# Gate and v of a pair of sequences in one block of row tiles, upper tile's terms first

## The chip, the cores and the metric

One core of a Trainium2 chip runs the whole kernel. The metric is device time in microseconds; a lower one is better.

## The reference

The input x has shape (1, 512, 384, 64): S = 512 sequences of N = 384 positions with 64 channels. It is normalised by groups (32 groups of two channels) and goes through a block of pair-weighted averaging with 8 heads of 32 channels:

```python
zn = layer_norm(z, gamma_z, beta_z)                 # z: (1, 384, 384, 128)
logits = einsum('bqkz,zh->bhqk', zn, w_z) + b_z + INF * (mask - 1)
w = softmax(logits, axis=-1)                        # (1, 8, 384, 384)
mn = layer_norm(group_norm(x), gamma_m, beta_m)
v = (mn @ w_v + b_v).reshape(B, S, N, 8, 32)
o = einsum('bhqk,bskhc->bsqhc', w, v)
g = sigmoid(mn @ w_g + b_g).reshape(B, S, N, 8, 32)
out = x + (o * g).reshape(B, S, N, 256) @ w_o + b_o
```

## The kernel before, in words

The first stage, some 400 us, makes the softmax weights from z (`wth`, and their low parts `wtl`, which lie in `reg_w`) and the statistics of the group norm. The second stage, the rest, works through the 256 pairs of sequences; the change touches only this stage. Products are taken in float16 with an operand split into a high and a low part, so that each product is three matmuls, its three terms: high by high, high by low, low by high (`TERMS` for gate and v: `(0, wvg_hi), (0, wvg_lo), (1, wvg_hi)`, where 0 and 1 are the high and the low part of the turned x).

Each engine has its own program, a loop over steps q written out for 8 pairs; `step(q)` issues work for several pairs, in an order written by hand. Engines meet through semaphores that count upwards (`x_pe`, `v_pe`, `g_pe`, `o_pe`, `p_pe` count what TensorE has done; `xt_sb`, `vh_sb`, `vl_sb`, `g_sb`, `gated_sb`, `ghi_sb`, `glo_sb`, `fin_sb` what ScalarE and VectorE have done). On TensorE step q holds:

- `average(c, a)` (L1047): weights by v for sequence c = 2q or 2q + 1, heads 4a to 4a + 3. Nine groups of four matmuls of 384 columns, each four on four column tiles of 32 columns (form 128\*32). Output goes to `ps_o[c % 2]`.
- `turn_x(q + 2)` (L1065): 24 transposes (form 128\*32) of the normalised x of a pair to `ps_xt`. They bring channels to the partitions: one sequence of the pair to partitions 0 to 63, the other to 64 to 127. ScalarE copies them to `xt` in `reg_a` (L668).
- `project(k, part)` (L1081): v of pair k = q + 2. The two sequences sit in two row tiles of the array, of 64 rows each (`HALVES`, form 64\*128), and write different PSUM banks. Part 0 has two blocks of 128 positions, part 1 the third; each block is three terms for two row tiles, six matmuls of 256 columns. ScalarE copies the result to the high part of v (`v_hi`, L649), VectorE subtracts for the low part (`v_lo`, L906).
- `gate_of(g, a)` (L1091): half a of the gate of pair g = q + 1. Six matmuls of 384 columns in the same two row tiles. ScalarE takes the sigmoid (L640).
- `output(q - 1)` (L1104 to L1106): 36 matmuls of 64 columns (form 128\*128). VectorE adds the result to the residual in `reg_o` (L930).

Between average and output, VectorE multiplies the average by the gate (`gated`, L912), ScalarE copies the high part (`gated_hi`, L654) and VectorE subtracts for the low part (`gated_lo`, L917). VectorE also takes the sums of the layer norm of groups of four pairs (L863 for the mean, L867 for the variance), which GpSimd applies.

In the loops of `project` and `gate_of` the term is the outer loop and the row tile the inner one:

```python
for n, (l, w) in enumerate(TERMS):
    for r, rows in enumerate(HALVES):
        last = mm(ps_g[:, r, 0:N], w[rows, D + a * P:D + (a + 1) * P], xt[rows, g % PERIOD, l, :],
                  start=n == 0, stop=n == 2)
```

PSUM is four double banks: `ps_o[0]`, `ps_o[1]`, `ps_g` (which the transposes share, through `ps_xt`) and `ps_v` (which output shares, in the columns behind v).

Of the kernel before, what the change touches and what calls it, by code (L numbers as in the profile page):

```python
# [30 lines left out]
F16 = mybir.dt.float16  # L31
# [16 lines left out]
LEAD = 2  # L48
AFTER = 2
RAW = 4  # L50


def pair_weighted(nc, x, z, mask, gamma_m, beta_m, gamma_z, beta_z, w_z, b_z, w_v, b_v, w_g, b_g, w_o, b_o, out):
# [29 lines left out]
    with ExitStack() as ctx:  # L83
# [199 lines left out]
        def ln_group(it, q, early, shift):  # L283

            for m in early:
                if isinstance(it, int) and PERIOD * it + q == early[m]:
                    return m
            m, r = divmod(q + shift, PAIRS)
            known = r == 0 and m > len(early)
            return m if known and (not isinstance(it, int) or 2 * it + m < NG) else None  # L290
# [257 lines left out]
        def _(act):  # L548
# [85 lines left out]
            def step(it, q):  # L634

                def sigmoid(g, a):
                    wait(act, g_pe, it, 2 * PERIOD, 2 * g + a + 1)
                    if a == 0:
                        wait(act, gated_sb, it, 2 * PERIOD, 2 * g - 2)
                    act.activation(gate[:, g % 2, :, a, :], ps_g[:, :, 0:N], ACT.Sigmoid, scale=wback[:, 1:2])\  # L640
                       .then_inc(g_sb, 1)

                def v_hi(k, part):
                    wait(act, v_pe, it, 2 * PERIOD, 2 * k + part + 1)
                    if part == 0:
                        wait(act, o_pe, it, 2 * PERIOD, 2 * k - 2 * R + 2)
                    else:
                        wait(act, p_pe, it, PERIOD, k - 2)
                    act.activation(v_rows(vh, k, part), ps_v[:, :, 0:D * (2 - part)], ACT.Copy).then_inc(vh_sb, 1)  # L649
# [6 lines left out]
                if exists(it, q, -1):  # L656
                    gated_hi(2 * q - 1)
                if exists(it, q, 1):
                    v_hi(q + 1, 1)
                m = ln_group(it, q, {1: 2, 2: 5}, 3)  # L660
                if m:
                    wait(act, ln_normed, it, 2, m + 1)
                    wait(act, x_pe, it, PERIOD, PAIRS * (m - 1))
                    store_hi(m)
                if exists(it, q, LEAD):
                    k = q + LEAD
                    wait(act, x_pe, it, PERIOD, k + 1)
                    act.activation(xt[:, k % PERIOD, :, :].rearrange("p l n -> p (l n)"), ps_xt[:, 0:2 * N], ACT.Copy)\  # L668
                       .then_inc(xt_sb, 1)
                    v_hi(k, 0)  # L670
                if exists(it, q, 0):
                    gated_hi(2 * q)
                if exists(it, q, 1):
                    sigmoid(q + 1, 0)
                m = ln_group(it, q, {1: 0, 2: 3}, 6)
                if m:
                    wait(act, ln_centred, it, 2, m + 1)
                    square(m)
                if exists(it, q, 1):
                    sigmoid(q + 1, 1)  # L680

# [4 lines left out]
        def _(dve):  # L686
# [215 lines left out]
            def step(it, q):  # L902

                def v_lo(k, part):
                    wait(dve, vh_sb, it, 2 * PERIOD, 2 * k + part + 1)
                    dve.tensor_tensor(v_rows(vl, k, part), ps_v[:, :, 0:D * (2 - part)], v_rows(vh, k, part),  # L906
                                      op=ALU.subtract).then_inc(vl_sb, 1)
# [7 lines left out]
                def gated_lo(c):  # L915
                    wait(dve, ghi_sb, it, 2 * PERIOD, c + 1)
                    dve.tensor_tensor(gt[:, c % 4, 1, :, :], ps_o[c % 2], gt[:, c % 4, 0, :, :],  # L917
                                      op=ALU.subtract).then_inc(glo_sb, 1)

                if exists(it, q, -1):  # L920
                    gated_lo(2 * q - 1)
                if exists(it, q, 1):
                    v_lo(q + 1, 1)
                if exists(it, q, -2):
                    k = q - 2
# [4 lines left out]
                    dve.scalar_tensor_tensor(o, ps_v[:, :, D:D + T * C], oscale[:, 0:1], o,  # L930
                                             ALU.mult, ALU.add).then_inc(fin_sb, 1)
                if exists(it, q, 0):
                    gated(2 * q)
                if exists(it, q, LEAD):
                    v_lo(q + LEAD, 0)
                if exists(it, q, 0):
                    gated_lo(2 * q)
                    gated(2 * q + 1)
                m = ln_group(it, q, {1: -1, 2: 2}, 8)
                if m:  # L940
                    wait(dve, ln_scaled, it, 2, m + 1)
                    mean_of(m, 0)
                m = ln_group(it, q, {1: -1, 2: 2}, 7)
                if m:
                    mean_of(m, 1)
                    wait(dve, ln_summed, it, 4, 2 * m + 2)
                    mean_out()
                m = ln_group(it, q, {1: 0, 2: 3}, 6)
                if m:
                    wait(dve, ln_squared, it, 2, m + 1)  # L950
                    variance_of(0)
                m = ln_group(it, q, {1: 0, 2: 3}, 5)
                if m:
                    variance_of(1)
                    wait(dve, ln_ssummed, it, 4, 2 * m + 2)
                    variance_out()

# [4 lines left out]
        def _(pe):  # L962
# [76 lines left out]
            def step(q):  # L1039
# [13 lines left out]
                def turn_x(k):  # L1053
                    m = k // PAIRS
                    if k % PAIRS == 0:
                        pe.wait_ge(xlo_done, m + 1)
                    if k > 1:
                        pe.wait_ge(g_sb, 2 * k - 2)
                    elif k:
                        pe.wait_ge(xt_sb, k)  # L1060
                    for l in range(2):
# [24 lines left out]
                def gate_of(g, a):  # L1086
                    if g + a:
                        pe.wait_ge(g_sb, 2 * g + a)
                    for n, (l, w) in enumerate(TERMS):
                        for r, rows in enumerate(HALVES):  # L1090
                            last = mm(ps_g[:, r, 0:N], w[rows, D + a * P:D + (a + 1) * P], xt[rows, g % PERIOD, l, :],  # L1091
                                      start=n == 0, stop=n == 2)
                    last.then_inc(g_pe, 1)

                def output(n):
                    pe.wait_ge(glo_sb, 2 * n + 2)
                    if n:
                        pe.wait_ge(fin_sb, n)
                    for r in range(2):
                        for t in range(T):  # L1100
                            o = ps_v[:, r, D + t * C:D + (t + 1) * C]
                            for a in range(2):
# [19 lines left out]
                if beyond:  # L1122
                    if q == -LEAD:
                        pe.wait_ge(wl_sb, 2 * T * (T - 1) + 2)
                    project(q + LEAD, 0)
                if ahead:
                    gate_of(q + 1, 0)
                if here:
                    if q:
                        pe.wait_ge(glo_sb, 2 * q)  # L1130
                    average(2 * q + 1, 0)
                    average(2 * q + 1, 1)
                if ahead:
                    gate_of(q + 1, 1)
# [28 lines left out]
```

## Time and profile before

| | us |
|---|---|
| median of 2 runs | 2918.55 (2918.2 to 2918.91) |
| the profiled execution | 2916.57 |
| its span, from the first to the last instruction | 2914.7 |
| TensorE busy with matmuls | 2788.9 |
| VectorE busy | 2166.7 |
| ScalarE busy | 1799.9 |
| GpSimd busy | 1730.3 |

Rows below come from that one execution. A row of the timeline gives the start in us from the span's start, the duration of the row, the engine (PE is TensorE, PEld its weight loads, DVE is VectorE, ACT is ScalarE, POOL is GpSimd), line, operation, output and inputs, form, and how many instructions are merged in it ("x2"). For a matmul the two numbers with a star are rows by columns of the part of the array that it uses. The duration of a matmul is a modelled one, from its start until its result is in; matmuls are pipelined, so what one costs is seen from one start to the next.

### The profile page before, as it was taken

To read this page: it belongs to the slowest core of one execution; us is meant where nothing else is said; L and a number is where in the kernel's file an instruction comes from. 1 tells how busy PE (TensorE), PEld (TensorE's weight loads), DVE (VectorE), ACT (ScalarE), POOL (GpSimd) and SP (SyncE) were. 2 spreads that over 40 slices of the span, in tenths; PEclk is the share of its full clock that TensorE was granted. 3 is DMA by queue.
4 is the path that set the end of the run, shared out by engine and by line. 5 is a ranking of instruction groups with operands and counts; after the bars stand their busy time and mean duration, and the time that the engine had idled before them with its cause. 6 is when DMAs were issued, how large, how long until landed. Compare 5 with 4: busy or idle time off the path is not lost.

```text
span 2914.7 us, 137912 instructions
## 1 busy us (share of the span) xinstructions
PE 2788.9 (96%) x62010; PEld 1847.2 (63%) x62010; DVE 2166.7 (74%) x3085; ACT 1799.9 (62%) x2424; POOL 1730.3 (59%) x624
## 2 busy tenths in 40 slices
PE   7887759999999999999999999999999999999998
PEld 4555536666666666666666666666666666666665
DVE  7999967777777777777777777777777777777775
ACT  4666546666666666666666666666666666666664
POOL 4767666665665565656555665565565656555640
PEclk9989969999999999999999999999999999999999
DMA  8988801011111111111111011111111111111111
GB/s 357 402 338 330 337 23 43 28 46 46 46 46 46 46 35 36 46 46 46 46 46 46 28 43 46 46 46 46 46 36 35 46 46 46 46 46 46 31 29 36
DMA packets 146942, 235.36 MB, mean 81 GB/s; under 512 B 4342, under 2 KB 135544, under 8 KB 135688
## 3 DMA queue, kind: packets, MB, share of 16 engines
q1 hardware_dynamic: 145216, 226.51, 22.2%
q8 instruction: 482, 7.90, 1.1%
q0 software_dynamic: 192, 0.59, 0.1%
q10 hardware_dynamic: 1032, 0.21, 0.0%
q14 instruction: 20, 0.16, 0.0%
HBM read 176.96 MB, written 50.33 MB: 78 GB/s over the span
## 4 chain that ended last, share of the span: by engine, by line
PE 85%; DVE 7%; issue 4%; POOL 2%; ACT 1%; ACTq 0%; DVEq 0%; DMA 0%; POOLq 0%
PE pair L1047 53%; PE pair L1081 9%; PE pair L1091 9%; DVE reg_o L826 4%; PE pair L1104 4%; PE pair L1106 3%; PE pair L1105 3%; PE pair L1065 3%; DVE reg_a L843 2%; DVE reg_g L791 0%; POOL ln_rstd L502 0%; POOL reg_z L492 0%; POOL reg_z L446 0%; POOL reg_z L504 0%; POOL reg_x L507 0%
## 5 line engine op out<-in xcount | busy, mean ns | idle before, releaser
L1047 PE MATMUL pair<-wth,reg_v 128*32 128x384 f16 x24576 | 1638.0, 327 | 0.0
L1047 PE MATMUL pair<-reg_w,reg_v 128*32 128x384 f16 x12288 | 1036.1, 326 | 0.7 <-issue 0.4
L1047 PEld LDWEIGHTS pair<-wth,reg_v 128*32 128x32 f16 x24576 | 659.5, 97 | 390.6 <-issue 82.4
L912 DVE SCALAR_TENSOR_TENSOR pair<-pair,reg_g 128x768 f32<-128x768 f32 x512 | 494.9, 967 | 388.8 <-PE pair L1047 388.7
L906 DVE TENSOR_TENSOR reg_v<-pair,reg_v 128x1024 f16<-128x1024 f32 (+1 forms) x512 | 487.8, 953 | 232.2 <-ACT reg_v L649 232.2
L640 ACT ACTIVATE reg_g<-pair,wback 128x768 f32<-128x768 f32 x512 | 462.1, 902 | 312.6 <-PE pair L1091 312.6
L649 ACT ACTIVATE reg_v<-pair 128x1024 f16<-128x1024 f32 (+1 forms) x512 | 414.9, 810 | 372.9 <-PE pair L1081 372.9
L917 DVE TENSOR_TENSOR reg_g<-pair,reg_g 128x768 f16<-128x768 f32 x512 | 487.9, 953 | 87.7 <-ACT reg_g L654 87.7
L502 POOL TENSOR_TENSOR ln_rstd<-ln_var,mhalf 128x24 f32<-128x24 f32 x64 | 268.7, 4198 | 408.3 <-DVE ln_var L873 408.3
L654 ACT ACTIVATE reg_g<-pair 128x768 f16<-128x768 f32 x512 | 411.5, 804 | 9.1 <-DVE pair L912 9.1
L1047 PEld LDWEIGHTS pair<-reg_w,reg_v 128*32 128x32 f16 x12288 | 330.6, 97 | 128.9 <-issue 2.2
L507 POOL TENSOR_TENSOR reg_x<-reg_z,reg_x 128x1512 f16<-128x1512 f32 x64 | 196.5, 3070 | 295.5 <-ACT reg_x L619 295.5
L668 ACT ACTIVATE reg_a<-pair 128x768 f16<-128x768 f16 x256 | 207.7, 811 | 253.5 <-PE pair L1065 253.5
L497 POOL TENSOR_TENSOR reg_z<-reg_z,ln_mean 128x1536 f32<-128x1536 f32 x64 | 176.7, 2762 | 290.9 <-DVE ln_mean L870 290.9
L1081 PE MATMUL pair<-wvg_hi,reg_a 64*128 64x256 f16 x3072 | 339.1, 272 | 5.1 <-DVE reg_v L906 2.6
L1091 PE MATMUL pair<-reg_a,wvg_hi 64*128 64x384 f16 x2048 | 336.6, 326 | 2.4 <-ACT reg_g L640 2.4
L1104 PEld LDWEIGHTS pair<-wo_hi,reg_g 128*128 128x128 f16 x3072 | 268.1, 98 | 56.5 <-issue 53.7
L1104 PE MATMUL pair<-wo_hi,reg_g 128*128 128x64 f16 x3072 | 298.4, 194 | 2.4 <-DVE reg_o L930 2.4
L1105 PE MATMUL pair<-wo_lo,reg_g 128*128 128x64 f16 x3072 | 295.8, 193 | 0.0
L1106 PE MATMUL pair<-wo_hi,reg_g 128*128 128x64 f16 x3072 | 295.8, 193 | 0.0
L1105 PEld LDWEIGHTS pair<-wo_lo,reg_g 128*128 128x128 f16 x3072 | 271.7, 98 | 0.0
L1106 PEld LDWEIGHTS pair<-wo_hi,reg_g 128*128 128x128 f16 x3072 | 271.5, 98 | 0.0
(138 smaller groups left out, 3835.2 us busy)
## 6 DMA issues: line engine op xcount, KB each, us to landing
reg_v<-in_x SPq DMA_DIRECT2D x12, 4096.0 KB, 13.0
out<-reg_o SPq DMA_DIRECT2D x64, 768.0 KB, 4.6
reg_x<-in_L_conv_z SPq DMA_DIRECT2D x36, 1024.0 KB, 11.8
reg_z<-in_L_conv_z SPq DMA_DIRECT2D x36, 1024.0 KB, 12.3
reg_x<-in_x SPq DMA_DIRECT2D x32, 768.0 KB, 6.6
reg_z<-in_x SPq DMA_DIRECT2D x32, 768.0 KB, 6.6
mk<-in_L_conv_mask POOLq DMA_DIRECT2D x3, 192.0 KB, 2.7
reg_w<-in_L_conv_w_v ACTq DMA_DIRECT2D x1, 64.0 KB
```

Source lines behind the costliest of these rows:

```text
L640: act.activation(gate[:, g % 2, :, a, :], ps_g[:, :, 0:N], ACT.Sigmoid, scale=wback[:, 1:2])\
L649: act.activation(v_rows(vh, k, part), ps_v[:, :, 0:D * (2 - part)], ACT.Copy).then_inc(vh_sb, 1)
L654: act.activation(gt[:, c % 4, 0, :, :], ps_o[c % 2], ACT.Copy).then_inc(ghi_sb, 1)
L906: dve.tensor_tensor(v_rows(vl, k, part), ps_v[:, :, 0:D * (2 - part)], v_rows(vh, k, part), op=ALU.subtract).then_inc(vl_sb, 1)
L912: dve.scalar_tensor_tensor(ps_o[c % 2], ps_o[c % 2], 1.0 / W_SCALE, gate[:, c // 2 % 2, c % 2, :, :], ALU.mult, ALU.mult).then_inc(gated_s ...
L917: dve.tensor_tensor(gt[:, c % 4, 1, :, :], ps_o[c % 2], gt[:, c % 4, 0, :, :], op=ALU.subtract).then_inc(glo_sb, 1)
L1047: last = mm(ps_o[c % 2][32 * j:32 * j + 32, a, :], v[:, b, T * s + k, h * HC:(h + 1) * HC], w[:, k, h, :], start=k == 0 and n == 0, stop=k ...
L1081: last = mm(ps_v[:, r, t % 2 * D:(t % 2 + 1) * D], xt[rows, k % PERIOD, l, t * P:(t + 1) * P], w[rows, 0:D], start=n == 0, stop=n == 2)
L1091: last = mm(ps_g[:, r, 0:N], w[rows, D + a * P:D + (a + 1) * P], xt[rows, g % PERIOD, l, :], start=n == 0, stop=n == 2)
L1104: mm(o, g_hi, wo_hi[:, a, :], start=a == 0, stop=False)
L1105: mm(o, g_hi, wo_lo[:, a, :], start=False, stop=False)
L1106: last = mm(o, g_lo, wo_hi[:, a, :], start=False, stop=a == 1)
```

## The change

The change does three things.

It reorders TensorE's step. Before: first half of the first average, transposes, second half, v part 0, gate half 0, second average, gate half 1, v part 1, output. After: first average whole, transposes, second average whole, gate half 0, v part 0, gate half 1, v part 1, output. In `project` and `gate_of` it swaps the two loops: row tile outside, term inside.

It gives gate and v other PSUM buffers, since they now follow one another: gate half 0 in `ps_g`, half 1 in `ps_o[0]`; v part 0 in `ps_v`, part 1 in `ps_g`; output in `ps_g`, the transposes in the first bank of `ps_v`. The waits of TensorE follow.

It reorders the steps of ScalarE and VectorE to match; the sums of the layer norm, one half of a group in each of four steps before, come both halves together in most groups, in two of four steps. The add to the residual comes one step earlier (`AFTER` is 1, not 2).

```diff
-        ps_xt = bank[4].bitcast(F16)
+        ps_ga, ps_vab = (ps_g, ps_o[0]), (ps_v, ps_g)
+        ps_xt = bank[6].bitcast(F16)
...
                 def project(k, part):
                     if part == 0:
                         pe.wait_ge(xt_sb, k + 1)
-                        if k > 3:
-                            pe.wait_ge(fin_sb, k - 3)
-                    if 2 * k + part > 0:
-                        pe.wait_ge(vl_sb, 2 * k + part)
+                    elif k:
+                        pe.wait_ge(g_sb, 2 * k - 1)
                     for t in range(T - 1) if part == 0 else (T - 1,):
-                        for n, (l, w) in enumerate(TERMS):
-                            for r, rows in enumerate(HALVES):
-                                last = mm(ps_v[:, r, t % 2 * D:(t % 2 + 1) * D],
+                        for r, rows in enumerate(HALVES):
+                            for n, (l, w) in enumerate(TERMS):
+                                last = mm(ps_vab[part][:, r, t % 2 * D:(t % 2 + 1) * D],
                                           xt[rows, k % PERIOD, l, t * P:(t + 1) * P], w[rows, 0:D],
                                           start=n == 0, stop=n == 2)
...
                 def gate_of(g, a):
-                    if g + a:
-                        pe.wait_ge(g_sb, 2 * g + a)
-                    for n, (l, w) in enumerate(TERMS):
-                        for r, rows in enumerate(HALVES):
-                            last = mm(ps_g[:, r, 0:N], w[rows, D + a * P:D + (a + 1) * P], xt[rows, g % PERIOD, l, :],
+                    if a == 0:
+                        pe.wait_ge(vl_sb, 2 * g + 2)
+                        if g > 2:
+                            pe.wait_ge(fin_sb, g - 2)
+                    elif g:
+                        pe.wait_ge(glo_sb, 2 * g - 1)
+                    else:
+                        pe.wait_ge(wl_sb, 2 * T * T)
+                    for r, rows in enumerate(HALVES):
+                        for n, (l, w) in enumerate(TERMS):
+                            last = mm(ps_ga[a][:, r, 0:N], w[rows, D + a * P:D + (a + 1) * P], xt[rows, g % PERIOD, l, :],
                                       start=n == 0, stop=n == 2)
...
                 if here:
-                    if q == 0:
-                        pe.wait_ge(wl_sb, 2 * T * T)
-                    if q:
-                        pe.wait_ge(glo_sb, 2 * q - 1)
+                    pe.wait_ge(g_sb, 2 * q + 2)
                     pe.wait_ge(vh_sb, 2 * q + 2)
                     pe.wait_ge(vl_sb, 2 * q + 2)
                     average(2 * q, 0)
+                    average(2 * q, 1)
                 if beyond:
                     turn_x(q + LEAD)
-                if here:
-                    average(2 * q, 1)
-                if beyond:
-                    if q == -LEAD:
-                        pe.wait_ge(wl_sb, 2 * T * (T - 1) + 2)
-                    project(q + LEAD, 0)
-                if ahead:
-                    gate_of(q + 1, 0)
                 if here:
                     if q:
                         pe.wait_ge(glo_sb, 2 * q)
                     average(2 * q + 1, 0)
                     average(2 * q + 1, 1)
+                if ahead:
+                    gate_of(q + 1, 0)
+                if beyond:
+                    project(q + LEAD, 0)
                 if ahead:
                     gate_of(q + 1, 1)
```

`turn_x` now waits for `vl_sb` (the low part of v's part 0 of the pair before), output also for the first sigmoid.

The order of TensorE's instructions in the loop, as it is written out, is shown at two places. In the names, `wvg_hi` and `wvg_lo` are the high and low parts of the projection weights, `reg_a` holds the turned x, `wth` the softmax weights and `reg_v` v. First the kernel before, the first of its two row-tile blocks in a step and the average behind it:

```order
L1081 MATMUL pair<-wvg_hi,reg_a 128x256 [waits vl_sb,fin_sb,xt_sb]
L1081 MATMUL pair<-wvg_hi,reg_a 128x256
L1081 MATMUL pair<-wvg_lo,reg_a 128x256 x2
L1081 MATMUL pair<-wvg_hi,reg_a 128x256 x4
L1081 MATMUL pair<-wvg_lo,reg_a 128x256 x2
L1081 MATMUL pair<-wvg_hi,reg_a 128x256 x2
L1091 MATMUL pair<-reg_a,wvg_hi 128x384 [waits g_sb]
L1091 MATMUL pair<-reg_a,wvg_hi 128x384
L1091 MATMUL pair<-reg_a,wvg_lo 128x384 x2
L1091 MATMUL pair<-reg_a,wvg_hi 128x384 x2
L1047 MATMUL pair<-wth,reg_v 32x384 [waits glo_sb]
```

The kernel after, from the end of the second average into the one block of the step:

```order
L1053 MATMUL pair<-wth,reg_v 32x384 x4
L1101 MATMUL pair<-reg_a,wvg_hi 128x384 [waits fin_sb,vl_sb]
L1101 MATMUL pair<-reg_a,wvg_lo 128x384
L1101 MATMUL pair<-reg_a,wvg_hi 128x384 x2
L1101 MATMUL pair<-reg_a,wvg_lo 128x384
L1101 MATMUL pair<-reg_a,wvg_hi 128x384
L1085 MATMUL pair<-wvg_hi,reg_a 128x256 [waits xt_sb]
L1085 MATMUL pair<-wvg_lo,reg_a 128x256
L1085 MATMUL pair<-wvg_hi,reg_a 128x256 x2
L1085 MATMUL pair<-wvg_lo,reg_a 128x256
L1085 MATMUL pair<-wvg_hi,reg_a 128x256 x2
```

Before, equal terms stand in twos (upper and lower tile) and an average follows the block; after, a term stands once, and the twos are the third term of one row tile and the first of the other.

The second place is VectorE's step in which a mean of the layer norm is due (`reg_z` holds the x being normalised). Before:

```order
L912 SCALAR_TENSOR_TENSOR pair<-pair,reg_g 128x2x384 [waits g_sb,o_pe]
L863 TENSOR_REDUCE ln_sum<-reg_z 128x12 [waits ln_scaled]
L917 TENSOR_TENSOR reg_g<-pair,reg_g 128x768 [waits ghi_sb]
L906 TENSOR_TENSOR reg_v<-pair,reg_v 128x2x256 [waits vh_sb]
L930 SCALAR_TENSOR_TENSOR reg_o<-pair,oscale,reg_o 128x384 [waits res_ready,p_pe]
```

After:

```order
L918 SCALAR_TENSOR_TENSOR pair<-pair,reg_g 128x2x384 [waits g_sb,o_pe]
L869 TENSOR_REDUCE ln_sum<-reg_z 128x12 [waits ln_scaled]
L869 TENSOR_REDUCE ln_sum<-reg_z 128x12
L876 TENSOR_SCALAR ln_mean<-ln_sum 128x24 [waits ln_summed]
L923 TENSOR_TENSOR reg_g<-pair,reg_g 128x768 [waits ghi_sb]
L912 TENSOR_TENSOR reg_v<-pair,reg_v 128x2x512 [waits vh_sb]
L912 TENSOR_TENSOR reg_v<-pair,reg_v 128x2x256 [waits vh_sb]
L959 SCALAR_TENSOR_TENSOR reg_o<-pair,oscale,reg_o 128x384 [waits res_ready,p_pe]
```

Both halves of the sum stand together now, and so do the two subtractions for v.

## Rows read from the trace of the kernel before

**Rows 1.** The page: busy time of each engine over the span.

```profile
PE 2788.9 (96%) x62010; PEld 1847.2 (63%) x62010; DVE 2166.7 (74%) x3085; ACT 1799.9 (62%) x2424; POOL 1730.3 (59%) x624
```

**Rows 2.** Busy time by stretch: the loop, and four pairs of it.

```profile
core 0: us, PE busy (x) PEld busy (x) DVE busy (x) ACT busy (x) POOL busy (x), PEclk, DMA share, GB/s
441.90:2889.37 2447.47, 2446.25 (x58737) 1612.31 (x58735) 1764.96 (x2130) 1530.30 (x1882) 1430.76 (x433) 1.00 0.15 43
1500.00:1538.96 38.96, 38.96 (x940) 25.69 (x938) 28.17 (x35) 24.34 (x30) 23.14 (x8) 1.00 0.15 43
```

**Rows 3.** Waits, whole span: us in total, times, longest us.

```profile
DVE pair L912 <- PE pair L1047: 388.7, 510, 5.0
...
PEld pair L1047 <- issue: 84.6, 268, 0.7
PEld pair L1091 <- issue: 81.7, 258, 0.3
PEld pair L1081 <- issue: 81.1, 255, 0.6
```

**Rows 4.** Timeline of TensorE: first matmuls of three output groups.

```profile
441.90 0.20 PE L1104 MATMUL pair<-wo_hi,reg_g 128*128 128x64 f16 x1
...
1514.79 0.20 PE L1104 MATMUL pair<-wo_hi,reg_g 128*128 128x64 f16 x1
...
2889.37 0.20 PE L1104 MATMUL pair<-wo_hi,reg_g 128*128 128x64 f16 x1
```

**Rows 5.** Timeline of TensorE, 1500.8 to 1509.8 us.

```profile
1500.84 0.33 PE L1091 MATMUL pair<-reg_a,wvg_hi 64*128 64x384 f16 x2
...
1501.26 0.34 PE L1047 MATMUL pair<-reg_w,reg_v 128*32 128x384 f16 x4
...
1503.86 0.34 PE L1047 MATMUL pair<-wth,reg_v 128*32 128x384 f16 x4
...
1504.31 0.33 PE L1091 MATMUL pair<-reg_a,wvg_lo 64*128 64x384 f16 x2
...
1504.63 0.27 PE L1081 MATMUL pair<-wvg_hi,reg_a 64*128 64x256 f16 x2
...
1504.85 0.27 PE L1081 MATMUL pair<-wvg_hi,reg_a 64*128 64x256 f16 x2
1505.05 0.20 PE L1104 MATMUL pair<-wo_hi,reg_g 128*128 128x64 f16 x1
...
1506.21 0.35 PE L1047 MATMUL pair<-wth,reg_v 128*32 128x384 f16 x4
...
1509.32 0.34 PE L1047 MATMUL pair<-wth,reg_v 128*32 128x384 f16 x4
...
1509.70 0.27 PE L1081 MATMUL pair<-wvg_lo,reg_a 64*128 64x256 f16 x2
```

**Rows 6.** Timeline of TensorE's weight loads, second pair of a block.

```profile
1504.14 0.10 PEld L1091 LDWEIGHTS pair<-reg_a,wvg_lo 64*128 64x128 f16 x2
```

**Rows 7.** Timeline of VectorE and ScalarE, 1500.7 to 1506.6 us.

```profile
1500.71 1.02 ACT L649 ACTIVATE reg_v<-pair 128x1024 f16<-128x1024 f32 x1 [1.40 <-PE pair L1081]
...
1501.77 1.23 DVE L906 TENSOR_TENSOR reg_v<-pair,reg_v 128x1024 f16<-128x1024 f32 x1 [0.84 <-ACT reg_v L649]
...
1504.25 0.97 DVE L912 SCALAR_TENSOR_TENSOR pair<-pair,reg_g 128x768 f32<-128x768 f32 x1 [0.39 <-PE pair L1047]
...
1504.84 0.90 ACT L640 ACTIVATE reg_g<-pair,wback 128x768 f32<-128x768 f32 x1 [1.60 <-PE pair L1091]
...
1505.13 0.94 DVE L867 TENSOR_REDUCE ln_ssq<-reg_a 128x12 f32<-128x768 f32 x1
...
1505.63 0.80 ACT L654 ACTIVATE reg_g<-pair 128x768 f16<-128x768 f32 x1
...
1506.32 0.60 ACT L649 ACTIVATE reg_v<-pair 128x512 f16<-128x512 f32 x1
...
1506.60 0.96 DVE L917 TENSOR_TENSOR reg_g<-pair,reg_g 128x768 f16<-128x768 f32 x1 [0.32 <-ACT reg_g L654]
```

More of the change, by code:

```diff
@@ L48 @@
 LEAD = 2
-AFTER = 2
+AFTER = 1
 RAW = 4
@@ L287, in ln_group @@
                     return m
+            if shift is None:
+                return None
             m, r = divmod(q + shift, PAIRS)
-            known = r == 0 and m > len(early)
+            known = r == 0 and m > 2
             return m if known and (not isinstance(it, int) or 2 * it + m < NG) else None
@@ L639, in sigmoid @@
                         wait(act, gated_sb, it, 2 * PERIOD, 2 * g - 2)
-                    act.activation(gate[:, g % 2, :, a, :], ps_g[:, :, 0:N], ACT.Sigmoid, scale=wback[:, 1:2])\
+                    act.activation(gate[:, g % 2, :, a, :], ps_ga[a][:, :, 0:N], ACT.Sigmoid, scale=wback[:, 1:2])\
                        .then_inc(g_sb, 1)
@@ L648, in v_hi, with half_high @@
                         wait(act, p_pe, it, PERIOD, k - 2)
-                    act.activation(v_rows(vh, k, part), ps_v[:, :, 0:D * (2 - part)], ACT.Copy).then_inc(vh_sb, 1)
+                    act.activation(v_rows(vh, k, part), ps_vab[part][:, :, 0:D * (2 - part)], ACT.Copy)\
+                       .then_inc(vh_sb, 1)
+                def half_high(m):
+                    if m:
+                        wait(act, ln_normed, it, 2, m + 1)
+                        wait(act, x_pe, it, PERIOD, PAIRS * (m - 1))
+                        store_hi(m)
                 def gated_hi(c):
@@ L669, in step @@
                        .then_inc(xt_sb, 1)
-                    v_hi(k, 0)
                 if exists(it, q, 0):
                     gated_hi(2 * q)
+                half_high(ln_group(it, q, {2: 5}, None))
                 if exists(it, q, 1):
                     sigmoid(q + 1, 0)
-                m = ln_group(it, q, {1: 0, 2: 3}, 6)
+                    sigmoid(q + 1, 1)
+                if exists(it, q, 0):
+                    gated_hi(2 * q + 1)
+                if exists(it, q, LEAD):
+                    v_hi(q + LEAD, 0)
+                    v_hi(q + LEAD, 1)
+                half_high(ln_group(it, q, {1: 1}, 5))
+                m = ln_group(it, q, {1: -1, 2: 3}, 7)
                 if m:
@@ L678, in step @@
                     square(m)
-                if exists(it, q, 1):
-                    sigmoid(q + 1, 1)
             steps(act, step)
@@ L905, in v_lo @@
                     wait(dve, vh_sb, it, 2 * PERIOD, 2 * k + part + 1)
-                    dve.tensor_tensor(v_rows(vl, k, part), ps_v[:, :, 0:D * (2 - part)], v_rows(vh, k, part),
+                    dve.tensor_tensor(v_rows(vl, k, part), ps_vab[part][:, :, 0:D * (2 - part)], v_rows(vh, k, part),
                                       op=ALU.subtract).then_inc(vl_sb, 1)
@@ L918, in gated_lo, with mean_rows, variance_rows @@
                                       op=ALU.subtract).then_inc(glo_sb, 1)
-                if exists(it, q, -1):
[L921 to L925, printed above, removed]
+                def mean_rows(m):
+                    if m:
+                        wait(dve, ln_scaled, it, 2, m + 1)
+                        mean_of(m, 0)
+                        mean_of(m, 1)
+                        wait(dve, ln_summed, it, 4, 2 * m + 2)
+                        mean_out()
+                def variance_rows(m):
+                    if m:
+                        wait(dve, ln_squared, it, 2, m + 1)
+                        variance_of(0)
+                        variance_of(1)
+                        wait(dve, ln_ssummed, it, 4, 2 * m + 2)
+                        variance_out()
+                if exists(it, q, 0):
+                    gated(2 * q)
+                    gated_lo(2 * q)
+                    gated(2 * q + 1)
+                mean_rows(ln_group(it, q, {1: -1}, 8))
+                variance_rows(ln_group(it, q, {1: 0}, 6))
+                if exists(it, q, 0):
+                    gated_lo(2 * q + 1)
+                if exists(it, q, LEAD):
+                    v_lo(q + LEAD, 0)
+                    v_lo(q + LEAD, 1)
+                if exists(it, q, -1):
+                    k = q - 1
                     n = k // PAIRS
@@ L929, in step @@
                     o = ob[:, n % 2, 2 * (k % PAIRS):2 * (k % PAIRS) + 2, :, :].rearrange("p s t c -> p s (t c)")
-                    dve.scalar_tensor_tensor(o, ps_v[:, :, D:D + T * C], oscale[:, 0:1], o,
+                    dve.scalar_tensor_tensor(o, ps_g[:, :, D:D + T * C], oscale[:, 0:1], o,
                                              ALU.mult, ALU.add).then_inc(fin_sb, 1)
[L932 to L956, printed above, removed]
+                mean_rows(ln_group(it, q, {2: 2}, None))
+                variance_rows(ln_group(it, q, {2: 3}, None))
             steps(dve, step)
@@ L1056, in turn_x @@
                         pe.wait_ge(xlo_done, m + 1)
[L1057 to L1060, printed above, removed]
+                    if k:
+                        pe.wait_ge(vl_sb, 2 * k - 1)
+                    else:
+                        pe.wait_ge(wl_sb, 2 * T * (T - 1) + 2)
                     for l in range(2):
@@ L1096, in output @@
                     pe.wait_ge(glo_sb, 2 * n + 2)
+                    if n + 2 < NP:
+                        pe.wait_ge(g_sb, 2 * n + 5)
                     if n:
```

12 lines of the change are left out of this document (2 added, 10 removed).

## The prediction

> **What bounds the kernel now.** I read the page first: TensorE is busy for 96% of the span, VectorE, its nearest rival, for 74% [rows 1]. A busy share is no proof, since ends of matmuls are modelled, so the second view is the stretch table: between 441.90 and 2889.37 us TensorE is busy for 2446 of 2447 us at a granted clock of 1.00 (its level of 2.4 GHz), while VectorE has 1765, ScalarE 1530 and GpSimd 1431 us of work there [rows 2]. The third is the table of waits: the long ones are all waits of VectorE and ScalarE for TensorE, and the one that TensorE itself shows is that of its weight loads "for issue", some 80 us for each of three lines [rows 3]. So TensorE's own stream of instructions is the bound, and the fourth view, its timeline, prices it. Output groups start at 1505.05 and 1514.79, a period of 9.74 us for a pair of sequences; from 441.90 to 2889.37 that gives 2447.47 / 9.74 = 251 periods [rows 4, 5]. With the piece ahead of the first output I count 252 pairs on which a change of TensorE's stream is paid in full.
>
> **How the row tiles run now.** In the timeline a row of L1091 or L1081 says "x2": the upper (SBUF partitions 0 to 63) and the lower row tile (64 to 127) start together. The next but one pair starts 0.32 us later for 384 columns (1504.31, 1504.63) and 0.22 us later for 256 columns (1504.63, 1504.85) [rows 5], so a pair takes 0.16 or 0.11. Averages give the first more finely: 16 groups from 1501.26 to 1503.86 are 0.1625 us each [rows 5]. Call one such distance a slot: 0.1625 for gate, 0.11 for v. A pair of sequences has 6 gate slots and 9 v slots: 6 x 0.1625 + 9 x 0.11 = 1.965 us, and all its 30 matmuls lie in them two by two.
>
> **Change 1: gate and v in one block.** Before, a pair changes five times between kinds of tiles (128*32, 64*128, 128*128); after, three times: the entry into and the exit from a second row-tile block go. An entry costs what the timeline has beyond the slots: 1503.86 to 1504.31 is 0.45 for two slots of 0.325, so 0.125; at 1509.32 to 1509.70 it is 0.38 - 0.1625 - 0.11 = 0.11. An exit: 1500.84 to 1501.26 is 0.42 for two slots, so 0.095 [rows 5]. I take 0.21 us for the two. Times 252: 53 us less.
>
> **Change 2: three terms of the upper tile, then three of the lower.** Each matmul still streams for its slot, but a tile can't take its next before its last has streamed. If TensorE starts matmuls in program order, the upper's second waits one slot, its third another, and only then does the lower's first start, beside the upper's third. The lower's third in turn runs beside the upper's first of the next group. I lay the block out by starts (U upper, L lower), in us from its first: gate U 0, U 0.1625, U and L 0.325, L 0.4875, L 0.65 with the first U of v. From there v's starts stand 0.11 apart: two groups of four steps, 8 x 0.11, to 1.53, where the second gate's first U starts with v's last L. Four gate slots on, at 2.18, the last v group starts; it takes four steps and a last streaming, 5 x 0.11. Altogether 8 x 0.1625 + 13 x 0.11 = 2.73 us against 1.965, 0.765 more. Times 252: 193 us more. That a lower matmul starts beside an upper one once both are ready, rows show. Its weights are there: the loads of the second pair run at 1504.14 for matmuls that start at 1504.31, ahead of a waiting matmul [rows 5, 6].
>
> The price of change 2 has two ends, since no row has two matmuls of one row tile in succession with another tile free. Below: nothing, if the lower tile's matmuls pass the waiting upper ones. Above: each matmul alone, 12 gate and 18 v slots, 3.93 us, that is 1.965 more and 495 us in all. I take the layout above, as every start in rows 5 stands in program order and neighbours in different tiles do overlap.
>
> The Trainium skill, in "TensorE: Matmul & The Clock Gate", Part 3 (what overlaps and what doesn't), says that matmuls start and end strictly in program order and that only weight loads are pulled ahead; by it the sum is the layout's, +193 us. "TensorEngine Tiling (Array Packing)", key properties, says that tiles operate independently and run weight loads and matmuls in parallel; read to its end, that would make change 2 free, and the time that of A below, 2866 us. The rows agree with both, since each pair in them alternates the tiles.
>
> **Change 3: new waits and buffers.** Four look close in the new order, timed from the block's start. (a) v's last part now writes the gate's first buffer and waits for its sigmoid: the first gate group ends at 0.65 + 0.33 = 0.98, the sigmoid starts 0.04 later and takes 0.90 [rows 5, 7], so 1.92 against a first use at 2.18: nothing, 0.26 us to spare. (b) The transposes of the next step need the high and low parts of v: second gate ends 2.18 + 0.33 = 2.51; ScalarE starts the sigmoid at 2.55, the gated copy 0.79 later, v's first copy 0.69 later [rows 7], which takes 1.02; VectorE's subtraction starts 0.04 later and takes 1.23: done at 6.32. TensorE is there after the block (2.73), the exit and output (0.09, and the 1.16 from 1505.05 to 1506.21 [rows 5]) and one average of 18 groups (18 x 0.1625 = 2.93): 6.91. Nothing, 0.59 to spare. (c) The second gate writes the buffer of the step's first average and waits for the low part of its gated product. That average's last matmuls start 3.5 us ahead of the block and end 0.34 later; 0.97, 0.80 and 0.96 us on VectorE, ScalarE and VectorE follow [rows 7], each with 0.04 for the handover, perhaps behind one operation of 0.6 us: ready by 0.3, needed at 1.53. (d) VectorE's two halves of a mean or variance (0.94 each [rows 7]) now follow one another, some 1.1 us more in two of four steps, ahead of a gated subtraction that waits for ScalarE until 2.55 + 0.79 + 0.80 = 4.14 anyway, with the mean done by 3.2. Behind each of these waits stands all of TensorE's queue, so an overrun of 0.1 us would cost 25 us. VectorE's work per four pairs stays at 28 of 39 us [rows 2], and GpSimd is idle for 16 of 39 us [rows 2]. The stages ahead of 441.90 us, the last two output groups and the transfers (15% of the DMA engines [rows 2]) are the same work; I put the ends at nothing.
>
> **The sum.** Against the profiled execution: 2916.57 - 53 + 193 = 3057 us. The median of the runs is 2918.55, 2 us above that execution, so 3058 us, 4.8% slower. A measurement of this kernel can tell about 2%, 58 us, from no change.
>
> **The rivals.**
> A. The lower tile doesn't wait for the upper: not slower. Place: the fourth matmul of each group of six. It decides as soon as the queue lets one matmul pass another that waits for its tile; then both tiles are fed without a break and 1.965 us stay. For it: the tiles' streams are separate, and weight loads do pass waiting matmuls [rows 6]. Against it: no row shows a matmul that passes another. Then only the 53 us remain: 2866 us, 1.8% faster. Wait (a) would be tight there (sigmoid done at 0.325 + 0.33 + 0.04 + 0.90 = 1.60, wanted at 1.63), so up to 25 us of that may be lost.
> B. No overlap at all where the tile changes, as when a matmul of the other tile waits for the stream before it to end, or its weights come late: 2918.5 + 495 - 53 = 3361 us. Against it: the two tiles start together in every pair of rows 5.
> C. The layout as forecast, and one of the waits of change 3 overruns by 0.1 to 0.3 us a pair: 3083 to 3134 us. For it: those chains have five hops, each hop taken at 0.04 us. Against: 0.26 us is the least to spare.
>
> **How the numbers follow.** Forecast 0.60, A 0.20, B 0.08, C 0.08, anything else 0.04. The forecast's own range is 3040 to 3095: the six slots more are read to 0.005 us each (6 x 252 x 0.005, 8 us), the switches to 0.03 us a pair (8 us), and above it there is room for most of C's least price. Both signs hold chances, and the wider range, 2855 to 3095, takes in A and leaves out B and most of C. Faster by over 2% needs A with a little more saved than the rows give: 0.04. Within 2%: the rest of A and some of "else", 0.18. Slower by over 2%: 0.78.
>
> **What would show it.** In the timeline after, upper and lower rows: starts of the same tile a slot apart; the block from its first gate matmul to the first output matmul 2.82 us by the forecast, 2.06 by A, 4.02 by B. The period of output groups: 10.30, 9.53 or 11.49 us. The waits "for issue" of the weight loads of v and of the average, some 80 us each now, gone; those of gate and output there as before. Granted clock 1.00 as before. If the period is right and the block's length is not, a wait has made up the difference, and the table of waits must name it with TensorE as the one that waits. The prediction is wrong if the fourth matmul of a group starts before the third.

## The result and the profile after

The changed kernel takes 2878.2 us (2 runs, 2876.16 to 2880.24) against 2918.55: ratio 0.986, interval 0.984 to 0.989. It is 1.4% faster where I had forecast 4.8% slower. The time is in the wide range, and it is that of rival A, the lower tile that doesn't wait: 2866 us, or up to 25 us more where the wait for the sigmoid is tight.

The page of the changed kernel, busy time of each engine, beside [rows 1]:

```profile
span 2878.4 us, 137851 instructions
PE 2750.6 (96%) x62010; PEld 1883.4 (65%) x62010; DVE 2174.1 (76%) x3085; ACT 1824.9 (63%) x2424; POOL 1732.4 (60%) x624
```

Each engine has as many instructions as before; the span is 36.3 us shorter and TensorE's matmuls are busy 38.3 us less. The stretch table over the same 251 periods and over four pairs, beside [rows 2]:

```profile
core 0: us, PE busy (x) PEld busy (x) DVE busy (x) ACT busy (x) POOL busy (x), PEclk, DMA share, GB/s
438.32:2851.85 2413.53, 2408.51 (x58736) 1647.16 (x58735) 1771.34 (x2129) 1555.46 (x1882) 1432.72 (x434) 1.00 0.15 43
1500.00:1538.28 38.28, 38.28 (x943) 26.19 (x939) 27.94 (x35) 24.76 (x31) 23.16 (x7) 1.00 0.15 44
```

The loop takes 2413.53 us instead of 2447.47, at the same granted clock. TensorE is still the bound. The waits of the changed kernel, beside [rows 3]:

```profile
ACT reg_g L643 <- PE pair L1101: 519.7, 507, 3.1
...
PEld pair L1101 <- issue: 81.4, 257, 0.3
PEld pair L1085 <- ACT reg_g L643: 66.1, 253, 0.5
PEld pair L1116 <- issue: 54.5, 254, 0.9
...
PEld pair L1053 <- issue: 5.5, 20, 0.8
```

The waits "for issue" of the average (84.6 before) and of v (81.1 before) are gone: two of the five changes of tile form went. Gate's and output's (L1101 and L1116, 81.4 and 54.5) stay at what they were. In the place of v's stands a wait for the sigmoid (L643), 253 times. The timeline of TensorE through one block, beside [rows 5]:

```profile
1506.72 0.34 PE L1053 MATMUL pair<-wth,reg_v 128*32 128x384 f16 x4
1506.99 0.34 PE L1101 MATMUL pair<-reg_a,wvg_hi 64*128 64x384 f16 x2
1507.16 0.33 PE L1101 MATMUL pair<-reg_a,wvg_lo 64*128 64x384 f16 x2
1507.33 0.33 PE L1101 MATMUL pair<-reg_a,wvg_hi 64*128 64x384 f16 x2
1507.49 0.28 PE L1085 MATMUL pair<-wvg_hi,reg_a 64*128 64x256 f16 x2
...
1508.47 0.33 PE L1101 MATMUL pair<-reg_a,wvg_hi 64*128 64x384 f16 x2
1508.67 0.29 PE L1085 MATMUL pair<-wvg_hi,reg_a 64*128 64x256 f16 x2
1508.79 0.28 PE L1085 MATMUL pair<-wvg_lo,reg_a 64*128 64x256 f16 x2
1508.90 0.28 PE L1085 MATMUL pair<-wvg_hi,reg_a 64*128 64x256 f16 x2
1509.11 0.20 PE L1116 MATMUL pair<-wo_hi,reg_g 128*128 128x64 f16 x1
```

The terms still stand in twos, high, low, high, though the program has three upper ones in a row: in the row at 1506.99 the first and the fourth instruction of the group start within 0.01 us of each other, long before the third, at 1507.33. That is the sign that I had named for the prediction being wrong. The block takes 2.12 us from its first matmul to output; the forecast was 2.82, A's 2.06. Most of the difference from A is at 1508.47 to 1508.67: 0.20 where a slot is 0.16. The sigmoid that v's last part waits for is this row of ScalarE:

```profile
1507.71 0.90 ACT L643 ACTIVATE reg_g<-pair,wback 128x768 f32<-128x768 f32 x1 [1.89 <-PE pair L1101]
```

It ends at 1508.61, 0.06 before v's last part starts.

### The profile page after: what moved, and what is told of

The parts are those of the page before. It is cut to its first block, busy times and chain, and to the rows that moved or that the text cites. A ratio compares the mean times of both kernels' runs of the same rounds, so it can differ in the third digit from the quotient of the medians.

```text
span 2878.4 us, 137851 instructions
## 1 busy us (share of the span) xinstructions
PE 2750.6 (96%) x62010; PEld 1883.4 (65%) x62010; DVE 2174.1 (76%) x3085; ACT 1824.9 (63%) x2424; POOL 1732.4 (60%) x624
## 4 chain that ended last, share of the span: by engine, by line
PE 85%; DVE 8%; issue 5%; POOL 2%; ACT 0%; ACTq 0%; DVEq 0%; DMA 0%; POOLq 0%
PE pair L1053 52%; PE pair L1101 10%; PE pair L1085 9%; DVE reg_o L832 4%; PE pair L1116 4%; PE pair L1118 3%; PE pair L1117 3%; PE pair L1071 3%; DVE reg_a L849 1%; DVE reg_g L797 1%; POOL ln_rstd L505 0%; POOL reg_x L510 0%; POOL reg_g L324 0%; POOL reg_z L507 0%; POOL reg_o L459 0%
## 5 line engine op out<-in xcount | busy, mean ns | idle before, releaser
L1053 PE MATMUL pair<-wth,reg_v 128*32 128x384 f16 x24576 | 1591.7, 327 | 1.0 <-ACT reg_g L643 1.0
L643 ACT ACTIVATE reg_g<-pair,wback 128x768 f32<-128x768 f32 x512 | 461.5, 902 | 519.8 <-PE pair L1101 519.7
L912 DVE TENSOR_TENSOR reg_v<-pair,reg_v 128x1024 f16<-128x1024 f32 (+1 forms) x512 | 466.3, 952 | 4.9 <-ACT reg_v L652 4.9
L652 ACT ACTIVATE reg_v<-pair 128x1024 f16<-128x1024 f32 (+1 forms) x512 | 387.6, 818 | 1.6 <-PE pair L1085 1.6
L1101 PE MATMUL pair<-reg_a,wvg_hi 64*128 64x384 f16 x2048 | 339.8, 326 | 4.1 <-DVE reg_g L923 4.1
L1116 PEld LDWEIGHTS pair<-wo_hi,reg_g 128*128 128x128 f16 x3072 | 268.9, 98 | 57.3 <-issue 54.5
L1116 PE MATMUL pair<-wo_hi,reg_g 128*128 128x64 f16 x3072 | 299.8, 194 | 2.9 <-DVE reg_o L959 2.4
L1118 PE MATMUL pair<-wo_hi,reg_g 128*128 128x64 f16 x3072 | 297.5, 193 | 0.0
L1117 PE MATMUL pair<-wo_lo,reg_g 128*128 128x64 f16 x3072 | 297.5, 193 | 0.0
L1118 PEld LDWEIGHTS pair<-wo_hi,reg_g 128*128 128x128 f16 x3072 | 272.5, 98 | 0.0
L1117 PEld LDWEIGHTS pair<-wo_lo,reg_g 128*128 128x128 f16 x3072 | 272.5, 98 | 0.0
```

The costliest lines, as they stand in the source:

```text
L643: act.activation(gate[:, g % 2, :, a, :], ps_ga[a][:, :, 0:N], ACT.Sigmoid, scale=wback[:, 1:2])\
L652: act.activation(v_rows(vh, k, part), ps_vab[part][:, :, 0:D * (2 - part)], ACT.Copy)\
L912: dve.tensor_tensor(v_rows(vl, k, part), ps_vab[part][:, :, 0:D * (2 - part)], v_rows(vh, k, part), op=ALU.subtract).then_inc(vl_sb, 1)
L1053: last = mm(ps_o[c % 2][32 * j:32 * j + 32, a, :], v[:, b, T * s + k, h * HC:(h + 1) * HC], w[:, k, h, :], start=k == 0 and n == 0, stop=k ...
L1101: last = mm(ps_ga[a][:, r, 0:N], w[rows, D + a * P:D + (a + 1) * P], xt[rows, g % PERIOD, l, :], start=n == 0, stop=n == 2)
L1116: mm(o, g_hi, wo_hi[:, a, :], start=a == 0, stop=False)
```

## The experiments

**Does the order inside the block matter?** Both kernels, each with only its loops swapped. In the changed kernel:

```diff
-                    for r, rows in enumerate(HALVES):
-                        for n, (l, w) in enumerate(TERMS):
+                    for n, (l, w) in enumerate(TERMS):
+                        for r, rows in enumerate(HALVES):
                             last = mm(ps_ga[a][:, r, 0:N], ...
```

(and the same in `project`).

> The changed kernel with the loops of project and gate_of swapped back: term outside, row tile inside, all else as changed. Theory P (passing): a matmul whose row tile is free starts although older ones wait for the other tile. Then the order inside a group of six is worth nothing, the period stays at about 9.57 us and the time at 2878 us, within 3 us. Theory F (starts in program order, as I had forecast): the changed kernel must have paid some 190 us for its order, which something else gave back; undoing the order would give it back again, some 2690 us. Third reading: the order itself gave the gain and one block nothing; then 2918 us here.

Measured: 2869.95 us, ratio 0.983 (0.982 to 0.985). The opposite swap, in the kernel before:

> The kernel before with only the two loops swapped: the three terms of the upper tile first, its two blocks of row tiles, buffers and waits as before. P: 2918 us, within 3 us, period 9.74. F: by my layout of starts, first block 8 x 0.11 + 5 x 0.1625 = 1.69 us instead of 1.15, second block 1.20 instead of 0.82, 0.93 us a pair, 252 pairs: 3152 us.

Measured: 2921.45 us, ratio 1.001 (0.9999 to 1.0019). So starts in program order are refuted twice, by 230 us in the second run. The order is nearly free, and upper first is the dearer one: the median distance of output groups is 9.55 us with alternating terms and 9.57 with the upper tile first in the changed kernel, 9.74 and 9.75 in the one before. (In the kernel before, 2921.45 against 2919.59 is not clear of the noise.) It follows that the one block gives 50 us and the order takes back some 8. Theory P had said 2878 within 3 us for the first run, and that missed by 8. The traces show where most of the order's price in the one block arises: on the median of some 150 blocks the lower tile's matmuls start 0.010 us behind the upper's instead of 0.003, gate half 0's sigmoid starts 0.720 us after the block's first matmul instead of 0.703, and v's last part, which waits for it, 0.018 us later.

**How far can a matmul pass?** Nine upper, then nine lower. A new function issues gate half 0 and v part 0 together:

```diff
...
+                    for r, rows in enumerate(HALVES):
+                        for n, (l, w) in enumerate(TERMS):
+                            last = mm(ps_ga[0][:, r, 0:N], ...
+                        if r:
+                            last.then_inc(g_pe, 1)
+                        for t in range(T - 1):
+                            for n, (l, w) in enumerate(TERMS):
+                                last = mm(ps_vab[0][:, r, t * D:(t + 1) * D], ...
+                    last.then_inc(v_pe, 1)
```

> The changed kernel with the first gate half and v's part 0 issued as nine matmuls of the upper tile and then nine of the lower (gate's signal comes on the lower tile's third). P with a window of at least nine matmuls and their nine weight loads: 2878 us, within 5 us. P with a window of only a few instructions: the lower tile starts late by up to six slots; up to 1.1 us a pair, at most 3155 us, and the timeline shows upper matmuls alone at the block's start.

Measured: 3054.59 us, ratio 1.046 (1.045 to 1.048). The timeline of TensorE at the start of a block (here L1112 is gate, L1118 is v of the new function):

```profile
1575.32 0.33 PE L1112 MATMUL pair<-reg_a,wvg_hi 64*128 64x384 f16 x1
1575.49 0.32 PE L1112 MATMUL pair<-reg_a,wvg_lo 64*128 64x384 f16 x1
1575.65 0.32 PE L1112 MATMUL pair<-reg_a,wvg_hi 64*128 64x384 f16 x1
1575.82 0.27 PE L1118 MATMUL pair<-wvg_hi,reg_a 64*128 64x256 f16 x1
1575.92 0.27 PE L1118 MATMUL pair<-wvg_lo,reg_a 64*128 64x256 f16 x1
1576.03 0.27 PE L1118 MATMUL pair<-wvg_hi,reg_a 64*128 64x256 f16 x1
1576.04 0.33 PE L1112 MATMUL pair<-reg_a,wvg_hi 64*128 64x384 f16 x1
1576.14 0.27 PE L1118 MATMUL pair<-wvg_hi,reg_a 64*128 64x256 f16 x1
1576.22 0.32 PE L1112 MATMUL pair<-reg_a,wvg_lo 64*128 64x384 f16 x1
```

Five upper ones run alone; the lower tile's first (the second L1112 series) starts 0.01 us after the upper's sixth. At that moment three of the nine upper ones have not started. So passing is real, and it ends somewhere: the lower's first, tenth in the program, started once no more than three upper ones were waiting.

**Column tiles.** In each average the loops over the three terms and the four column tiles are swapped, or the tile is the outermost loop:

```diff
                     for k in range(T):
-                        for n, (v, w) in enumerate(((vh, wth), (vh, wtl), (vl, wth))):
-                            for j in range(4):
+                        for j in range(4):
+                            for n, (v, w) in enumerate(((vh, wth), (vh, wtl), (vl, wth))):
```

> The changed kernel with the averages in another order: for each k the three terms of one column tile, then of the next, instead of term by term over the four tiles. If passing is a matter of row tiles alone (each with a stream of its own) and column tiles start in program order, each group of twelve takes 9 slots instead of 3: 12 groups of twelve a pair, 6 x 0.1625 more each, 11.7 us a pair, some 5800 us. If column tiles pass as row tiles do: 2878 us, within 5 us.

Measured: 2883.86 us, ratio 0.988 (0.986 to 0.990), 6 us above the changed kernel where 5 were allowed; the timeline has all four tiles together:

```profile
1500.21 0.37 PE L1053 MATMUL pair<-wth,reg_v 128*32 128x384 f16 x4
1500.38 0.36 PE L1053 MATMUL pair<-reg_w,reg_v 128*32 128x384 f16 x4
```

When the fourth tile's first starts here, two matmuls wait for each of three tiles, six in all. One window over all tiles that ends at three waiting would not allow that; a queue for each tile would. With the tile outermost, nine in succession:

> The changed kernel with each average issued as nine matmuls of the first column tile, then nine of the second, third and fourth. Theory Q (queue per tile): matmuls are handed out in program order to their tile, where three can wait behind the one that runs; a fourth waiting one holds up all that follow, for whichever tile. I read the three from the run with nine upper matmuls first: the lower tile's first starts when the upper's sixth does, with three of the nine still waiting. Stepping the order through such queues gives 13.7 us for the four halves of average of a pair instead of 5.9: period 17.4 us, some 4850 us. With two places 16.1 us (5450 us), with four 11.3 us (4230 us). Theory W (one window over all tiles, long enough for what was seen with three columns deep) or no limit: 2878 us if the window holds 27 matmuls and their loads, otherwise something in between with no relation to three.

Measured: 5029 us, ratio 1.723. The start of an average:

```profile
2424.80 0.34 PE L1053 MATMUL pair<-wth,reg_v 128*32 128x384 f16 x1
2424.97 0.33 PE L1053 MATMUL pair<-reg_w,reg_v 128*32 128x384 f16 x1
2425.14 0.49 PE L1053 MATMUL pair<-wth,reg_v 128*32 128x384 f16 x2
2425.46 0.33 PE L1053 MATMUL pair<-reg_w,reg_v 128*32 128x384 f16 x1
2425.62 0.49 PE L1053 MATMUL pair<-wth,reg_v 128*32 128x384 f16 x3
2425.80 0.47 PE L1053 MATMUL pair<-reg_w,reg_v 128*32 128x384 f16 x2
```

Nine matmuls of one tile are high, low, high three times. The first rows (x1, x1, x2, x1) are five matmuls of one tile, a slot apart and alone; with the sixth, at 2425.62, another tile starts: three waiting again. The time is 180 us above the 4850 expected, the period 18.03 us against 17.4; I had stepped the four halves in one row, and with the transposes between them and the queues emptied at the block the same stepping gives 17.8, and 20.1 with two places, 15.5 with four. So two and four places are out. The last 0.2 is open; the block of gate and v takes no longer than in the changed kernel, so it lies in the averages and transposes.

**Four or five in succession.** Gate half 0 and v part 0 again, nine per tile, in chunks that change the tile (`for size in (4, 4, 1):` or `(5, 4)`, upper then lower in each).

> The changed kernel with the nine matmuls per row tile of gate half 0 and v part 0 issued as four upper, four lower, four upper, four lower, one and one. Theory Q with three waiting places: one runs and three wait, so the lower's first starts at once; 2878 us, within 4 us. With two places only: the lower starts a slot late, 0.16 us a pair, 2917 us.

> The same with five upper, five lower, four upper, four lower. Theory Q with three places: the fifth holds up the queue until the second starts, so the lower tile runs one gate slot late to the end of the block: 0.156 us a pair more, 39 us, 2917 us. With four places or more: 2878 us.

Measured: 2903.63 us (ratio 0.995, 0.994 to 0.997) and 2931.49 us (1.005, 1.003 to 1.006). The starts are as theory Q has them: with four, all stand in twos, with five the lower's first comes beside the upper's second, one slot late. But both times are too long, the first by 25 us and the second by 14. In the second the gate's own last matmuls end a slot late, and the sigmoid with them, which leaves v's last part waiting; in the first they are in time. The timeline of TensorE and of ScalarE, four in succession (L1117 is the chunked gate):

```profile
1497.08 0.35 PE L1117 MATMUL pair<-reg_a,wvg_hi 64*128 64x384 f16 x2
1497.25 0.34 PE L1117 MATMUL pair<-reg_a,wvg_lo 64*128 64x384 f16 x2
1497.41 0.34 PE L1117 MATMUL pair<-reg_a,wvg_hi 64*128 64x384 f16 x2
...
1498.56 0.34 PE L1101 MATMUL pair<-reg_a,wvg_hi 64*128 64x384 f16 x2
1498.86 0.29 PE L1085 MATMUL pair<-wvg_hi,reg_a 64*128 64x256 f16 x2
```

```profile
1497.91 1.93 ACT L643 ACTIVATE reg_g<-pair,wback 128x768 f32<-128x768 f32 x2 [2.04 <-PE pair L1117]
```

The gate's last pair ends at 1497.41 + 0.34 = 1497.75, but the sigmoid starts at 1497.91, 0.16 later instead of 0.05. So v's last part starts 0.30 after the gate's, not 0.20. Ahead of the lower gate matmuls the program has one more upper one here, the first of v. That gave the next theory, S.

> As the run with four upper first, but in chunks of three (gate half 0), four and two (v part 0). There the fourth upper matmul, v's first term, stood ahead of the lower gate matmuls in the program, and the sigmoid started 0.06 us after that fourth one's end, 0.16 after the end of the gate's last. Theory S (a matmul's signal is given only when all matmuls older than it in the program have ended): here only gate matmuls are older, so the sigmoid starts 0.05 us after the gate's last end, four in succession still cost nothing, and the time is 2878 us, within 4 us. If four in succession cost 0.11 us a pair by themselves (a queue of two, a late load), it stays at 2904 us.

Measured: 2878.26 us, ratio 0.986 (0.985 to 0.988). Its timelines:

```profile
1486.17 0.33 PE L1117 MATMUL pair<-reg_a,wvg_hi 64*128 64x384 f16 x2
...
1487.31 0.34 PE L1101 MATMUL pair<-reg_a,wvg_hi 64*128 64x384 f16 x2
1487.51 0.29 PE L1085 MATMUL pair<-wvg_hi,reg_a 64*128 64x256 f16 x2
```

```profile
1486.55 0.90 ACT L643 ACTIVATE reg_g<-pair,wback 128x768 f32<-128x768 f32 x1 [1.82 <-PE pair L1117]
```

The sigmoid starts 0.05 after the gate's end (1486.50), and the chunk of four, now in v, costs nothing. Theory S and the three waiting places both stand. Other blocks say the same. On the median of some 150 blocks, counted from a block's first matmul, the sigmoid starts at 0.720 us in the changed kernel and in this run, at 0.830 with four in succession. With five it is 0.940, that is 0.22 later, where the gate's own last matmul is only 0.17 later; there two upper matmuls of v stand ahead of it in the program, and the last of them ends behind it.

**What the wait for the sigmoid costs.** The sigmoid of gate half 0 is taken over half of the positions in the loop, so this run leaves out a part of the gate:

```diff
-                    act.activation(gate[:, g % 2, :, a, :], ps_ga[a][:, :, 0:N], ACT.Sigmoid, ...
+                    n = N if a or isinstance(it, int) else N // 2
+                    act.activation(gate[:, g % 2, :, a, 0:n], ps_ga[a][:, :, 0:n], ACT.Sigmoid, ...
```

> The changed kernel with the sigmoid of gate half 0 taken over 192 of the 384 positions in the steps of the loop (the other half of that gate is left as it was; the output is not that of the reference). It is about 0.4 us shorter. If the 0.17 us a pair that the change gave, instead of 0.21, are short because v's part 1 waits for this sigmoid, the last v group starts at its slot, the period falls from 9.57 to about 9.54 us and the time by some 7 us to 2871. If the rest is a cost of the new order or of the tiles' switches, it stays at 2878 us.

Measured: 2865.83 us, ratio 0.982 (0.980 to 0.984). Its sigmoid takes 0.58 us and v's last part follows at its slot:

```profile
1483.75 0.33 PE L1102 MATMUL pair<-reg_a,wvg_hi 64*128 64x384 f16 x2
1483.91 0.28 PE L1086 MATMUL pair<-wvg_hi,reg_a 64*128 64x256 f16 x2
```

The period is 9.525 us by the median, 0.215 less than 9.74. So the wait costs 0.045 us a pair, and without it the one block gives what its two changes of form were priced at. The 0.02 us of the order, above, is for the most part in these 0.045 and doesn't come on top.

**A version on top.** Alternating terms, and the variance of one group taken a step later in the start of the loop:

```diff
+                variance_rows(ln_group(it, q, {2: 4}, None))
                 if exists(it, q, 0):
                     gated(2 * q + 1)
...
-                variance_rows(ln_group(it, q, {2: 3}, None))
```

> Terms alternating in the changed kernel (2870 us) and, besides, the variance of the third group's layer norm a step later in the start of the loop, where VectorE's small operation stood beside GpSimd's for 3.1 us in place of 0.18 and TensorE then waited 3.6 us for the gated product. If that wait goes, 2867 us; if GpSimd and TensorE's transposes are only late a little further on, 2870 us.

Measured: 2867.18 us, ratio 0.982 (0.981 to 0.984), the fastest version that computes everything; the 3.6 us wait is gone from the trace, and the time is that expected for it. Against the 2869.95 of alternating terms alone it is 2.8 us less; the two were measured on different chips, where the kernel before itself spreads over 4 us, so that gain is not clear of the noise.

## Why the prediction was wrong

- **The step that failed** is change 2, the layout by starts: "the upper's second waits one slot, its third another, and only then does the lower's first start". It was priced at 193 us. It costs nothing in slots, since matmuls of a free tile pass waiting ones; the swap of the loops costs some 8 us in all. I had named its lower end, zero, and rival A with its place and point of decision, and gave A 0.20. The layout rested on an absence: all rows before alternated the tiles, so they could not tell the two apart, and I counted "every start stands in program order" as evidence though the order of issue and the order of free tiles were the same there.
- The rule of the Trainium skill that I leant on ("TensorE: Matmul & The Clock Gate", Part 3: matmuls start and end in program order) doesn't hold for starts in this trace: fourth and first start together at 1506.99. Its other half, ends in order, agrees with the late sigmoid at four in succession, as far as a signal shows an end; the ends in the rows themselves are modelled. The Trainium skill's other sentence, that tiles work independently ("TensorEngine Tiling (Array Packing)", key properties), agrees with the runs up to the three waiting places.
- **Change 1**, two changes of tile form at 0.21 us: right in mechanism and size; the run with the short sigmoid shows 0.215.
- **Change 3 (a)**, the wait for the sigmoid: nothing under the forecast, "up to 25 us" under A. It was 0.045 us a pair, 11 us. The other waits cost nothing in the steady loop; (c) overran twice in the loop's first steps, as the next point shows.
- **The ends at nothing** was off. By the median period the stretch of 251 periods should be 0.17 x 251 = 43 us shorter, but it is only 33.9 us shorter; some 9 us went to longer steps, about two thirds of them to the first four. The longest wait among them is wait (c), for the low part of the gated product, which I had put at nothing. In TensorE's timeline of the changed kernel:

```profile
460.93 0.34 PE L1101 MATMUL pair<-reg_a,wvg_hi 64*128 64x384 f16 x2 [3.57 <-DVE reg_g L923]
```

- The sum, put right: 53 for the form changes, less 11 for the sigmoid, less 9 for the longer steps, is 33 in the loop (33.9 by the table); the stretch begins 3.6 us earlier (438.32 against 441.90) and the end takes 1.2 us more: 36, the span's difference. (What the prediction calls the first output is the second of 256 output groups, and three, not two, follow the stretch; the count of 251 periods is right.)

## What to carry to other kernels

Matmuls of different row or column tiles need not alternate in the program: up to four in succession for one tile kept the others fed here, five did not, and nine cost 176 us on two tiles (in gate half 0 and v's part 0 alone) and 2150 us on four. Signals do wait for older matmuls, so a matmul whose result another engine waits for should have no less urgent one ahead of it in the program. Where a trace can't tell two orders apart because they coincide in it, give them like chances, whatever rule speaks for one; and gather instructions of one tile form, since each change of form cost 0.1 us on TensorE's stream.

## What the hardware showed that I had not expected

- Three matmuls can wait for one tile while later ones start on another; the fourth waiting holds up all that follow. Shown on two row tiles (nine and five in succession) and on four column tiles (nine). The count is for each tile by itself: with three in succession on four column tiles six waited, two for each of three, and nothing was held up.
- A semaphore count by a matmul came only once an older matmul, on the other tile, had ended: 0.16 us after its own end instead of 0.05.
- A small VectorE operation of 0.18 us took 3.15 us beside a GpSimd operation that ended at the same time, in the changed kernel's start of the loop. The timelines of VectorE and of GpSimd:

```profile
455.03 3.15 DVE L879 TENSOR_SCALAR ln_var<-ln_ssq 128x24 f32<-128x24 f32 x1
```

```profile
454.69 3.45 POOL L495 TENSOR_TENSOR reg_z<-reg_z,gn_rstd 128x1536 f32<-128x1536 f32 x1
```

In the kernel before, the same operation (L873) took 179 ns on the mean of its 64 times, in the changed one 439. The whole traces bear it out. Before, 63 of the 64 started with no GpSimd instruction running, and took 0.18 us. In the changed kernel 46 of the 64 started while one was running; 34 of these took longer than 180 ns, and each of the 34 ended 0.03 to 0.04 us after the GpSimd instruction. None ended before it. The Trainium skill, "SBUF — State Buffer", in the section "SBUF: two separate sides", says that VectorE and GpSimd share a pair of ports which one instruction holds for its whole length while the other blocks, if VectorE's runs in a mode with two ports or has two inputs in SBUF. The rows agree with the blocking; which mode this operation ran in, no run here shows, and none was made to test it.
